# A spectral mixer: the next image's first transform ahead of the current group's second inverse transform

**Trace summary.** One profiled execution on the slowest core, in us unless ns is written; L12 is line 12 of the kernel. 1 busy time (PEld: TensorE's weight loads), 2 busy tenths in 40 slices (PEclk: granted clock), 3 DMA queues, 4 the chain that ended last, 5 costly groups with the idle time before them and its releaser, 6 DMA issues.

```text
span 640.0 us, 16499 instructions; the slowest of 8 cores (634.0 to 640.0 us)
## 1 busy us (share of the span) xinstructions
PE 586.2 (92%) x6480; PEld 503.0 (79%) x6480; DVE 521.7 (82%) x1117; ACT 444.3 (69%) x817; POOL 377.6 (59%) x462
## 2 busy tenths in 40 slices
PE   5959999989997999997997999998999799999695
PEld 5957888869996788877996778886998687776694
DVE  1735888879977799988996879997996879998796
ACT  4634778767756588877775678886775656666684
POOL 3067556622578866640569966661358886664298
PEclk9987999999997999999999999999999899999898
DMA  8942740000746661120673584022373710000054
GB/s 236 253 130 75 195 122 15 14 9 34 226 138 218 217 213 48 32 66 31 196 232 124 188 240 140 14 63 58 93 235 102 231 47 14 13 15 13 18 198 181
DMA packets 43062, 75.07 MB, mean 117 GB/s; under 512 B 7429, under 2 KB 15338, under 8 KB 42986
## 3 DMA queue, kind: packets, MB, share of 16 engines
q1 hardware_dynamic: 42976, 74.03, 38.0%
q10 hardware_dynamic: 10, 0.00, 0.0%
HBM read 44.98 MB, written 25.17 MB: 110 GB/s over the span
## 4 chain that ended last, share of the span: by engine, by line
PE 64%; DVE 14%; POOL 10%; ACT 4%; issue 3%; DMA 3%; SPq 0%; POOLq 0%; ACTq 0%; DVEq 0%
PE banks L609 13%; PE banks L572 12%; PE banks L509 9%; PE banks L565 7%; PE banks L535 4%; PE banks L539 3%; PE banks L541 3%; PE banks L540 3%; PE banks L626 2%; PE banks L628 2%; PE banks L627 2%; DVE banks L969 2%; DVE t_rest L999 2%; DVE zt L980 1%; PE banks L640 1%
## 5 line engine op out<-in xcount | busy, mean ns | idle before, releaser
L427 POOL TENSOR_TENSOR rest<-xs,high 96x512 f16<-96x512 f32 (+2 forms) x136 | 148.8, 1115 | 5.3 <-ACT high L728 0.4
L422 POOL CAST high<-xs 96x1024 f16<-96x1024 f32 x60 | 62.1, 1035 | 96.2 <-PE banks L572 96.2
L461 POOL TENSOR_TENSOR ring<-ring,above 128x252 f32<-128x252 f32 x72 | 48.6, 675 | 101.7 <-DVE ring L1009 101.2
L969 DVE SCALAR_TENSOR_TENSOR banks<-banks,scaled,above 128x768 f32<-128x768 f32 (+1 forms) x60 | 60.7, 1012 | 23.5 <-ACT above L753 23.5
L626 PE MATMUL banks<-gh_high,zt 128*128 128x128 f16 x384 | 73.1, 226 | 5.6 <-DVE zt L992 5.6
L509 PE MATMUL banks<-fx_scaled,xt 128*128 128x128 f32 x576 | 75.0, 276 | 0.0
L609 PE MATMUL banks<-w_t_high,t_high 128*128 128x192 f16 x260 | 64.5, 248 | 11.1 <-DVE t_rest L959 8.9
L627 PE MATMUL banks<-gh_rest,zt 128*128 128x128 f16 x384 | 73.0, 226 | 0.0
L628 PE MATMUL banks<-gh_low,zt 128*128 128x128 f16 x384 | 72.8, 225 | 0.0
L509 PEld LDWEIGHTS banks<-fx_scaled,xt 128*128 128x128 f32 x576 | 69.3, 192 | 0.6
L539 PE MATMUL banks<-fh_high,yt 128*128 128x128 f16 x384 | 67.4, 220 | 2.5 <-DVE xs L946 1.4
(11 more groups left out here) (164 smaller groups left out, 1882.6 us busy)
## 6 DMA issues: line engine op xcount, KB each, us to landing
xt<-x SPq DMA_DIRECT2D x48, 512.0 KB, 5.5
ring<-x SPq DMA_DIRECT2D x72, 256.0 KB, 3.9
out<-ring SPq DMA_DIRECT2D x72, 256.0 KB, 2.9
out<-xt SPq DMA_DIRECT2D x24, 256.0 KB, 2.0
t_high<-t_high SPq DMA_DIRECT2D x116, 32.0 KB, 1.9
zt<-w SPq DMA_DIRECT2D x1, 192.0 KB
zt<-w SPq DMA_DIRECT2D x1, 144.0 KB
mir<-mirror SPq DMA_DIRECT2D x1, 128.0 KB, 15.6
```

Of the source, the lines that this page charges most:

```text
L427: last = nc.gpsimd.tensor_tensor(rest[k % 2][:, part, 0:m * P], xs[k % 2][:, part, 0:m, :].rearrange("c k m -> c (k m)"), high[k % 2][0:C, ...
L969: nc.vector.scalar_tensor_tensor(d, d, lam[n % 2], above[:, 0:m, :], ALU.add, ALU.min).then_inc(z_ready, 1)
```

**Timings so far.**

| what | value |
|---|---|
| time, median of 3 runs | 640.09 us (639.26 to 640.29) |
| the profiled execution's own time | 641.88 us |
| its span, first to last instruction of the slowest core | 640.0 us (cores: 634.0 to 640.0) |
| TensorE busy (matmul) | 586.2 us, 92% |
| VectorE busy | 521.7 us, 82% |
| ScalarE busy | 444.3 us, 69% |
| GpSimd busy | 377.6 us, 59% |
| chain that ended last | PE 64%, DVE 14%, POOL 10%, ACT 4% |
| ScalarE idle ahead of `copy_odd` (L781), released by GpSimd's L462 | 16.9 us, 3 times |
| mean granted TensorE clock, slowest core | 0.970 |

**Reference program.**

```python
xs = jnp.fft.rfft2(xf32, axes=(1, 2))              # x: (4, 128, 128, 768), float32
xs = xs.reshape(B, H, Wm, NUM_HEADS, BLOCK)        # 8 heads of 96 channels
o1r = relu(einsum(xr, w1[0]) - einsum(xi, w1[1]) + b1[0])
o1i = relu(einsum(xi, w1[0]) + einsum(xr, w1[1]) + b1[1])
o2r = einsum(o1r, w2[0]) - einsum(o1i, w2[1]) + b2[0]
o2i = einsum(o1i, w2[0]) + einsum(o1r, w2[1]) + b2[1]
out_c = softshrink(o2r, 0.01) + 1j * softshrink(o2i, 0.01)
return jnp.fft.irfft2(out_c.reshape(B, H, Wm, C), s=(H, W), axes=(1, 2)) + x
```

**Change tried.** On TensorE, ScalarE and VectorE alike, the work of A for group g + 4 moves from behind the work of F for group g - 2 to ahead of it. Nothing else is different; the instructions are the same ones.

```diff
@@ TensorE
                     stage_e(n, g)
+                    if more and g + HEAD < GROUPS:
+                        stage_a(n + 1, g + HEAD)
                     if g >= LAG:
                         stage_f(n, g - LAG)
-                    if more and g + HEAD < GROUPS:
-                        stage_a(n + 1, g + HEAD)
                     if more and g in JOINED:
                         stage_b(n + 1, JOINED.index(g))
@@ ScalarE
                     split_u(n, g)
+                    if more and g + HEAD < GROUPS:
+                        split_y(n + 1, g + HEAD)
                     if g >= LAG:
                         copy_odd(n, g - LAG)
-                    if more and g + HEAD < GROUPS:
-                        split_y(n + 1, g + HEAD)
@@ VectorE
                     rest_u(n, g)
+                    if more and g + HEAD < GROUPS:
+                        rest_y(n + 1, g + HEAD)
                     if g >= LAG:
                         add_even(n, g - LAG)
-                    if more and g + HEAD < GROUPS:
-                        rest_y(n + 1, g + HEAD)
```

**After the run.** Run time went up by 0.83%.

The changed kernel takes 645.84 us in the median against 639.75 us; the ratio is 1.0083, with a 95% interval of 1.0056 to 1.0111. By this ratio it is slower by about 5.3 us. The prediction had 640.7 us, in a range up to 642.2. In some executions a part of the cores was granted a lower clock and took about 20 us longer or more; ratios leave these executions out, and means over cores count only cores whose mean granted clock was above 0.96.

The account below looks back on a forecast made before the run. The prediction took TensorE to bound the kernel where the change acts; 0.89 us later less 0.60 us gained, and B's 0.1 us wait gone, left about 0.2 us in each of three images: 0.6 us, so 640.7 us, range 639.2 to 642.2.

Parts of the forecast that it names:

- What bounds the stage: Stage of the last transforms: TensorE runs E, F and A without a gap, except one standstill an image, made by GpSimd.
- Moving A ahead of F removes no work: TensorE, stage of the last transforms: the reordering removes no work; only the standstill ahead of F of group 19 can matter.
- one A takes 0.89 us: TensorE: one A takes 0.89 us, so each group's copy and addition come about 0.89 us later.
- The release by GpSimd comes 0.89 us later: After group 12: GpSimd waits for VectorE's addition, so scaling the biases and releasing ScalarE should come 0.89 us later.
- 0.60 us are given back: VectorE's split of Y for group 22 is done before the blocked copy, gaining 0.60 us; F of group 19 0.29 us later.
- B's wait for the last split of Y absorbs 0.1 us: B started about 0.1 us behind the end of F, waiting for the last split of Y; that wait goes.
- B comes 0.2 us later: Start of B, after the last F: about 0.2 us later in each of three images.
- TensorE's order sets the pace from there: From B on, TensorE's order sets the pace as before.
- The sum: Three images have this stage: 3 x 0.2 = 0.6 us, so 640.7 us; the last image does not change.
- The strongest way to the slower side: VectorE, nearly full, gives nothing of the 0.60 us back; all 0.89 us remains: 3 x 0.89 = 2.7 us, 642.8 us.

**Why the prediction was wrong.**

Once an image, in the last stage, TensorE stands still: after group 12 GpSimd scales the biases, ScalarE's copy of group 16 waits for that, VectorE waits for the copy, and F of group 19 waits for VectorE, 3.1 us long. The changed kernel is slower mainly because this F comes 0.97 us later in each of three images, on every core. I had forecast 0.29 us. Of the 0.97 us, 1.58 are a later start of GpSimd's long job, and 0.61 are given back. The later start has two parts: A now stands ahead of F, and thirteen A up to there cost 0.053 us more each.

That the loss follows the lateness of this F is shown by two kernels in between. With only the halves of F put around A, F came 0.59 us late and the mean span of a core grew by 2.1 us; with only ScalarE and VectorE reordered, F came 0.95 us late and the span grew by 3.1 us. In the change itself F came 0.97 us late, and the three images grew by 3.3 us together.

- **What bounds the stage.** I had TensorE without a gap up to the standstill, and GpSimd's scaling of the biases as the cause of the standstill: right. With the scaling left out, the standstill went and the old order took 624.3 us, about 16 us less than the 639.4 and 641.0 us beside it.
- **"Moving A ahead of F removes no work", and one A takes 0.89 us.** This is the first step that failed. A takes 0.94 us behind E and 0.89 us behind F. Its first float32 weight load of 0.11 us starts with the last matmul ahead of it; behind F the next one follows after 0.11 us, behind E after 0.056 us. I took the duration of A from a place where it stood behind F and moved it unchanged. The price is 0.053 us, but 18 times an image. With the scaling left out, the new order took 2.2 us longer than the old one, 2.7 us in the mean of the cores, and 0.96 us longer from the first E to C in every image. That is the price alone.
- **The release by GpSimd comes 0.89 us later, as F stands behind one A.** The mechanism was right, the size was not: 1.58 us. F of group 12 stands behind 13 of the dearer A, 13 x 0.053 = 0.69 us, and 0.89 + 0.69 = 1.58. The scaling began at 36.03 instead of 34.45 us behind E of group 0. I had priced the one A that F now waits for, and not what thirteen of them add up to.
- **0.60 us are given back, as VectorE's split of Y no longer stands between the release and F.** Right: 0.61 us. From the first scaling to F there are 14.16 us in the two kernels with the old order of ScalarE and VectorE and 13.55 to 13.57 us in those with the new. 1.58 - 0.61 = 0.97.
- **B's wait for the last split of Y absorbs 0.1 us, B comes 0.2 us later, and TensorE's order sets the pace from there.** This failed too. B came 0.46 us later in the mean and C 0.36, so of the 0.97 us more was absorbed than I said. It did not stay absorbed, as waits for other engines follow. Up to the merge (L580) the lag grew back to 1.04 us: 0.28 in the wait for VectorE's last addition inside the first block of C, 0.16 ahead of the merge, and 0.24 in between. Most of the 0.24 is the clock. That stretch took 6.8 us at the full clock and 8.3 us where TensorE was granted the lower of its two levels in it, which was so in 1 of 24 cases before and in 4 of 24 after. That the change makes this more frequent is not shown: there is one profiled execution of each. Nor is it shown what the time would gain if one of the two waits went.
- **The sum.** I had 3 x 0.2 = 0.6 us. Measured are three images of 1.11 us, 3.3 us; in the profiled execution the mean span grew by only 2.7 us, because the first E happened to start 0.6 us earlier. The time is that of the slowest core and grew by 5.3 us. In the profiled execution of the changed kernel the slowest core lay 4.35 us behind the mean, and 3.8 of these arose in the three images; it was at the lower clock for 38.3 us against a mean of 33.4, and two of the four cases of 8.3 us were its own. In the kernel before, the slowest core lay 3.0 us behind the mean, of which 2.0 were there before the first E. So the 2 us that the three images do not explain lie in how far the slowest core is from the mean, for which its clock is one cause; whether the change makes this worse is open.

Is the dearer A or the later copy to blame? Both act through one chain, and either alone suffices to lose time. With TensorE's order kept and only ScalarE and VectorE changed, the scaling began 1.55 us late, F 0.95 us late, and one execution took 643.4 us (639.4 and 641.0 for the kernel before beside it). With the halves of F around A, so that A is cheap but F still ends behind it, the scaling began 1.20 us late, F 0.59 us, and the mean span grew by 2.1 us. With only TensorE's order changed nothing was given back (14.16 us from the scaling to F, as before), and the kernel took 0.62% longer. In the change itself 0.69 of the 1.58 us come from the dearer A; by this sum F would be 0.28 us late without them, which is what I forecast.

The strongest way to the slower side that I named, that nothing is given back, is not what happened: 0.61 us were given back, and the lag was larger than I allowed for.

**What to carry to other kernels.**

The duration of a group of matmuls belongs to the pair of it and its predecessor: look at how many columns the last matmul ahead of a slow weight load has, and take the price from a place with the same neighbour. The kernel before had one: at the start of the stage, for groups 4 and 5, A stood behind E and took 0.95 us. When work moves ahead of a step that starts a long blocking job on another engine, count the shift at that step over all rounds up to it, not over one.

A long job on a helper engine that blocks in program order is worth more than its own wait. Leaving out the scaling of the biases, which showed as 3.1 us of standstill three times, gave about 16 us. Part of the rest is the clock: a core was at the lower level for 21.9 us instead of 31.9.

**What was not expected of the hardware.**

- A float32 weight load took 0.111 us from start to start; a pair of a float16 load and a matmul of 128 columns took 0.056 us (12 of E in 0.67 us). So half of a float32 load showed behind a matmul of 128 columns, and none of it behind one of 252.
- The standstill also costs clock. In 21 of 24 cases (8 cores, 3 images) of the kernel before, and in 22 of 24 of the changed one, TensorE was granted the lower of its two levels (1.2 instead of 2.4 GHz) for a stretch that began around the end of the standstill. With the standstill gone this happened in none of 24, in either order; from E of group 0 to E of the next image there were 144.4 us in the mean instead of 149.8.
- GpSimd's small scalings are reported with 0.75 to 0.77 us, but start 0.83 to 0.84 us apart (182.47, 183.31, 184.15). The Trainium skill, "Perfetto Trace Analysis", section "GPSIMD Engine Instruction", advises to time this engine by the spacing of starts; the trace agrees, by 10% here.
